# Routing weights repeated over partitions straight from their rows in SBUF, without a scratch in DRAM

**Profiler page.** One profiled execution on the slowest core, in us unless ns is written; L12 is line 12 of the kernel. 1 busy time (PEld: TensorE's weight loads), 2 busy tenths in 40 slices (PEclk: granted clock), 3 DMA queues, 4 the chain that ended last, 5 costly groups with the idle time before them and its releaser, 6 DMA issues.

```text
span 98.1 us, 1427 instructions
## 1 busy us (share of the span) xinstructions
PE 83.3 (85%) x421; PEld 63.2 (64%) x421; DVE 79.1 (81%) x174; ACT 54.5 (56%) x105; POOL 58.1 (59%) x55
## 2 busy tenths in 40 slices
PE   0001999998589999989999999999999999999970
PEld 0001787754355577968877688877878787787860
DVE  1077958998999999396799899997785889998980
ACT  0604479896406399944625448698524557546700
POOL 0030555887970949393999985700027999499500
PEclk9999999999999999999999999999999999999999
DMA  2699896105991000000000000000499700000003
GB/s 48 198 366 406 325 414 259 40 7 168 423 330 51 0 0 3 0 0 0 0 7 0 0 3 0 0 0 7 66 362 374 251 25 0 0 0 0 0 0 107
DMA packets 4199, 10.40 MB, mean 106 GB/s; under 512 B 592, under 2 KB 2128, under 8 KB 3936
## 3 DMA queue, kind: packets, MB, share of 16 engines
q1 hardware_dynamic: 3328, 9.21, 26.6%
q10 hardware_dynamic: 864, 1.11, 3.3%
HBM read 9.76 MB, written 0.56 MB: 105 GB/s over the span
## 4 chain that ended last, share of the span: by engine, by line
PE 64%; ACT 14%; DVE 7%; DMA 6%; issue 4%; ACTq 1%; DVEq 0%
PE bank L852 12%; PE bank L813 11%; PE bank L814 10%; PE bank L815 10%; DMA xr<-x_tiles 6%; PE bank L859 6%; ACT L435 3%; ACT sg L435 2%; PE bank L957 2%; ACT near L426 2%; ACT w_hi L402 2%; PE bank L788 2%; ACT hid_hi L442 2%; DVE hid_lo L674 2%; PE bank L910 1%
## 5 line engine op out<-in xcount | busy, mean ns | idle before, releaser
L355 POOL TENSOR_TENSOR hid<-raw,spread 128x512 f32<-128x512 f32 x22 | 34.4, 1579 | 16.9 <-DMA spread<-comb_rows 10.0
L435 ACT ACTIVATE sg<-bank 128x512 f32<-128x512 f32 (+1 forms) x28 | 16.7, 598 | 24.3 <-PE bank L815 24.1
L674 DVE TENSOR_TENSOR hid_lo<-hid,hid_hi 128x512 fp32r<-128x512 f32 (+1 forms) x27 | 24.7, 919 | 1.7 <-ACT hid_hi L442 1.7
L813 PE MATMUL bank<-xT_hi,w_hi 128*128 128x512 f32 (+1 forms) x55 | 22.9, 416 | 0.6 <-DVE hid L667 0.4
L814 PE MATMUL bank<-xT_lo,w_hi 128*128 128x512 f32 (+1 forms) x55 | 21.8, 396 | 0.0
L815 PE MATMUL bank<-xT_hi,w_lo 128*128 128x512 f32 (+1 forms) x55 | 21.7, 395 | 0.0
L323 POOL TENSOR_TENSOR w_lo<-w,w_hi 128x384 fp32r<-128x384 f32 x13 | 14.2, 1101 | 7.0 <-ACT w_hi L402 7.0
L667 DVE TENSOR_TENSOR raw<-sg,bank 128x512 f32<-128x512 f32 x22 | 15.0, 681 | 4.1 <-ACT sg L435 2.6
L442 ACT CAST hid_hi<-hid 128x512 fp32r<-128x512 f32 (+1 forms) x27 | 16.5, 616 | 0.5 <-DVE hid L667 0.5
L813 PEld LDWEIGHTS bank<-xT_hi,w_hi 128*128 128x128 f32 (+1 forms) x55 | 10.3, 187 | 4.4 <-issue 1.5
L815 PEld LDWEIGHTS bank<-xT_hi,w_lo 128*128 128x128 f32 (+1 forms) x55 | 10.2, 186 | 2.6
(11 more groups left out here) (137 smaller groups left out, 124.1 us busy)
## 6 DMA issues: line engine op xcount, KB each, us to landing
spread<-comb_rows SPq DMA_DIRECT2D x2, 1024.0 KB, 8.7
w<-wall SPq DMA_DIRECT2D x2, 768.0 KB, 11.6
spread<-comb_rows SPq DMA_DIRECT2D x2, 768.0 KB, 5.2
spread<-comb_rows SPq DMA_DIRECT2D x4, 256.0 KB, 3.7
w<-wall SPq DMA_DIRECT2D x1, 576.0 KB, 10.3
c_sb<-c SPq DMA_DIRECT2D x1, 488.5 KB, 7.4
w<-wall SPq DMA_DIRECT2D x1, 384.0 KB, 8.5
outT<-xrT SPq DMA_DIRECT2D x3, 128.0 KB, 6.3
```

The costliest lines, as they stand in the source:

```text
L355: nc.gpsimd.tensor_tensor(hid[:, m % 4, :], raw[:, m % RAW, :], spread[:, min(c - NSH, E), :], ALU.mult).then_inc(scaled, 1)
L435: nc.scalar.activation(sg[0:wc, m % 3, :], gate_bank(m)[0:wc, :], ACT.Silu).then_inc(silu_done, 1)
L674: nc.vector.tensor_tensor(hid_lo[0:wc, m % 4, :], hid[0:wc, m % 4, :], hid_hi[0:wc, m % 4, :].bitcast(F32), ALU.subtract).then_inc(lo_done, 1)
L813: nc.tensor.matmul(dst, wh, xT_hi[:, g, :], start=True, stop=False)
```

**Old kernel.**

| | us |
|---|---|
| median of three runs (lowest, highest) | 99.8 (99.35, 113.12) |
| profiled execution, its own time | 99.95 |
| its span | 98.1 |
| TensorE busy | 83.3 (85%) |
| VectorE busy | 79.1 (81%) |
| GpSimd busy | 58.1 (59%) |
| ScalarE busy | 54.5 (56%) |

**Reference program.**

```python
x = x + xattn(layernorm(x), ctx, ctx)                # 16 heads, window of 65 keys
h = layernorm(x)
scores = softmax(h @ gate_w.T)                       # 8 experts
topk_w, topk_i = top_k(scores, 2)
topk_w = topk_w / (topk_w.sum(-1) + 1e-20) * 2.5
combine = zeros((T, 8)).at[arange(T)[:, None], topk_i].set(topk_w)
g = silu(einsum('td,edf->etf', h, w_gate)) * einsum('td,edf->etf', h, w_up)   # f = 176
y = einsum('te,etd->td', combine, einsum('etf,efd->etd', g, w_down))
x = x + y + (silu(h @ sw_gate) * (h @ sw_up)) @ sw_down                       # shared, f = 352
```

**Modification.** The store of `combT` to the DRAM tensor `comb_rows` and the wait for it go. Where three transfers (of one, three and four experts) read the rows back from DRAM repeated over 128 partitions, there are now eight, one for each expert, that read the expert's row of `combT` in its one partition 128 times. The ninth transfer reads the eight rows of `combT` sixteen times each. The semaphores keep their pieces, so GpSimd waits for one, three and four transfers.

```diff
                 sp.wait_ge(combT_ready, g + 1)
-                sp.dma_start(comb_rows[g], combT[:, g, :]).then_inc(comb_stored, 16)
-                sp.wait_ge(comb_stored, 16 * (g + 1))
                 for i, (a, b) in enumerate(PIECES):
                     if g == 1:
                         sp.wait_ge(scaled, b)
-                    sp.dma_start(spread[:, a:b, :], comb_rows[g:g + 1, a:b, :].partition_broadcast(P)).then_inc(ld_spread[i], 16)
+                    for e in range(a, b):
+                        sp.dma_start(spread[:, e, :], combT[e:e + 1, g, None, :].to_broadcast([1, P, GT])).then_inc(ld_spread[i], 16)
                 if g == 1:
                     sp.wait_ge(scaled, NEXP)
-                sp.dma_start(spread[:, E, :], comb_rows[g, :, None, :].to_broadcast([E, P // E, GT])).then_inc(ld_spread[-1], 16)
+                sp.dma_start(spread[:, E, :], combT[:, g, None, :].to_broadcast([E, P // E, GT])).then_inc(ld_spread[-1], 16)
...
-                pool.wait_ge(ld_spread[piece], 16 * (g + 1))
+                pool.wait_ge(ld_spread[piece], 16 * (g + 1) * ([b - a for a, b in PIECES] + [1])[piece])
```

**Outcome.** Change in run time: +119.0%.

The kernel now takes 218.19 us (median; 217.72 to 219.6), against 99.95 us for the kernel before beside it: ratio 2.1898, 95% interval 2.1736 to 2.2059. One of the four runs before took 113.12 us; the ratio leaves it out as a slow run. The profiled span grew from 98.1 to 216.3 us, by 118.2 us.

What follows compares the result with a forecast made beforehand. Bound before by attention chains, then TensorE; now by one-partition reads. From 20 us, first group's pieces land by 101, ninth transfer 107; second group starts 117, lands 204; some 8 us more give 212 us, range 99 to 230.

Steps and rivals of the forecast that it cites:

- The rate: Repeated reads of an expert's row in one partition: about one engine's rate, 26 GB/s, so 10 us per expert's 256 KB.
- When the pieces land: First group's weights: from 20 us, pieces land at about 31, 61 and 101 us; second group's weights follow at 117.
- The step that missed: the ninth transfer and the end: Second group's weights land 87 us after 117, at 204; last three chunks and the end take some 8 us more.
- twice the assumed rate: Case for the repeated reads out of one partition: at double 26 GB/s the sum gives about 133 us.
- The scratch's round trip of 1.5 us: Between the store's issue and the first broadcast's: 1.5 us removed, on no path that ends last.
- The rival, one partition feeding all sixteen engines at the old rate (99.5 us): Expert reads keep the old rate; only the unneeded 1.5 us goes, time stays 99.5 us; chance within 2% 0.19.

**Why the prediction of 212 us was right in size, and where its sum was off.**

- **The main cause.** The kernel takes 218.19 us in place of 99.95 because each expert's row lay in one partition and was read 128 times. Such reads were served at 27 to 28 GB/s with the 16 DMA engines nine tenths busy, so 256 KB took 9.4 us where 1 MB had taken 8.7 us out of DRAM, and GpSimd waited for each piece. With the DRAM scratch put back as the source, and the nine transfers kept, the kernel took 99.5 us against 99.48 us before: nothing else in the change costs anything that can be measured.
- **The rate.** "I expect all readers of one partition to be served at about one engine's rate": the size held. The estimate was 26 GB/s and 10 us per expert, a sixteenth of the 419 GB/s before; measured were 28 GB/s and 9.4 us. With half the bytes in the second group's eight transfers the kernel took 180.1 us, and four transfers took 18.20 in place of 37.63 us, so it is a rate in bytes. That it is about the rate of one DMA engine is a match of two numbers; the next point shows that it belongs to the source.
- **What the rate belongs to.** The sum spoke of one partition. It is wider. Three runs first put each expert's row on 16 partitions and then read four of these, 32 times each. Four side by side, read by one transfer at a time, gave 22 to 25 GB/s and 275.3 us; the same transfers free to overlap took 195.08 us; with the four partitions four apart it was 101 GB/s and 129.91 us. The Trainium skill (SBUF — State Buffer, Door 1) puts four neighbours behind one port and gives 27.6 GB/s for partitions 0 to 3; the runs agree with both, in 28 GB/s for one row and 25 against 101 GB/s for the two placements. The kernel after fits too, though no run tested it: within the two stretches of slow transfers its two slices at 38 and 39 GB/s are those in which the transfers pass from the fourth expert's row to the fifth (GpSimd has the fourth at 61.80 and 161.68 us), from one group of four partitions to the next.
- **When the pieces land.** Forecast for the first group: 31, 61 and 101 us; GpSimd could scale at 33.55, 61.80 and 99.43 us. The second group's transfers were to start at 117 us, 16 us after the last piece, and started at 121.49 us, 22 us after it.
- **The step that missed: the ninth transfer and the end.** The sum had the second group's weights land 87 us after their start: 81 us for the eight experts (as from 20 to 101 us in the first group) and 6 us for the ninth transfer. Then came 8 us for the last three chunks and the end, as if GpSimd still had to wait for the ninth transfer. It did not: GpSimd went on with the last four experts at 198.95 us, 77.5 us after the start, and ran through six chunks without a stop (9.27 us). From 198.95 us to the end took 17.4 us, where the sum had 14. The experts' weights, 3.5 us early, and the end, 3.4 us longer, cancel, which is luck; the later start, 4.5 us, leaves 216.3 us of span against 212. The time of 218.19 us holds some 1.9 us more outside the span, which the sum left out.
- **The range.** 99 to 230 us held the outcome without the loss as well, so it tests little; the times at which the pieces land are the better test. The forecast's time at twice the assumed rate, about 133 us, does not come out of its terms: two loads of 43.5 us, the 20 us ahead, 10 us between and 8 us at the end make 125 us. No run had that rate.
- **The scratch's round trip of 1.5 us was said to lie on no path that ends last.** No run took it away by itself, so this stays open. What speaks for it is the trace of the kernel before: from 60 to 94.9 us the chain that ended last goes through TensorE alone, past the 9.51 us that GpSimd waits for weights.
- **The rival, one partition feeding all sixteen engines at the old rate (99.5 us)**, is refuted by 28 GB/s at a DMA share of 0.90.

**What to carry to other kernels.**

A repeated read is priced by where its source lies, not by its bytes alone: here a row in one SBUF partition gave 28 GB/s, and a scratch in DRAM, for a round trip of 1.5 us, up to 419 GB/s, fifteen times as much. If a broadcast must stay in SBUF, its source should lie on several partitions that are not neighbours (four apart gave 101 GB/s where four neighbours gave 25; no other spacing was run). A high DMA busy share is no proof of bandwidth (0.90 went with 28 GB/s, 1.04 with 419); the GB/s beside it is read first.

**What the runs showed that was not expected.**

- Issues were held while transfers were slow. The kernel after issues its first two transfers in about half a microsecond each, as the chain that ended last shows (start, duration, queue and line), and then SyncE is held for about as long as one transfer takes:

```profile
21.57 0.55 SPq L285
22.17 0.60 SPq L285
22.80 6.78 SPq L285
29.63 9.59 SPq L285
39.27 9.59 SPq L285
```

The median of 31.9 us from issue to landing fits some three transfers of 9.6 us in the queue. Only SyncE is held; what it has left to issue are the stores of the results, which come at 186.47 us in place of 72.21 us.

- The granted clock adds to it. While TensorE stood still it fell to 0.50 (1.2 of 2.4 GHz; 145 to 160 us), and after the last piece of weights TensorE began again at that level. Its timeline near the end (matmuls start 0.43 us apart, later 0.23 to 0.24):

```profile
202.63 0.63 PE L812 MATMUL bank<-xT_hi,w_hi 128*128 128x512 f32 x1
203.06 0.63 PE L813 MATMUL bank<-xT_lo,w_hi 128*128 128x512 f32 x1
203.49 0.63 PE L814 MATMUL bank<-xT_hi,w_lo 128*128 128x512 f32 x1
...
206.28 0.40 PE L813 MATMUL bank<-xT_lo,w_hi 128*128 128x512 f32 x1
206.52 0.40 PE L814 MATMUL bank<-xT_hi,w_lo 128*128 128x512 f32 x1
```

TensorE's busy time rose from 83.3 to 100.6 us for the same 421 matmuls. Much of it lies where the chain that ended last goes through the SyncE queue and the weights, and costs nothing there. In the last stretch nine matmuls took 4.5 us (200.92 to 205.40 us) where 0.235 us each would make 2.1 us. That costs 2.4 us at most, as GpSimd was scaling without a stop beside them.

- In the runs that read four source partitions for each expert, windows with a transfer under way had a DMA share of 0.23 to 0.26, about four of sixteen engines, where a row repeated from one partition kept 0.90.
